# A linear-attention and expert layer on eight cores: 16 of 24 weight slabs split later, and the tail of each query chunk emitted one chunk later

**Profile.** The page is one execution under the profiler, slowest core; times in us unless marked ns, Lnnn a source line. Parts: engine busy times, 40 slices in busy tenths (PEclk is TensorE's granted clock), DMA queues, the critical chain, the costliest instruction groups (busy, mean ns, idle before and its releaser), DMA issues.

```text
span 6891.4 us, 62616 instructions; the slowest of 8 cores (6841.3 to 6891.4 us)
## 1 busy us (share of the span) xinstructions
PE 4961.7 (72%) x24588; PEld 2673.2 (39%) x24588; DVE 1288.6 (19%) x2703; ACT 1195.4 (17%) x1324; POOL 208.0 (3%) x380
## 2 busy tenths in 40 slices
PE   0000859789797849788794668688797948798896
PEld 0000435344444424444443334344444424444444
DVE  1112121211111121111112221211111121111112
ACT  1112343210101020100102443301101020101101
POOL 1000000000000000000000000000000000000000
PEclk9999979889797869789896788798898969798897
DMA  4545120212111021101112121111021121111021
GB/s 140 155 168 182 43 74 25 71 37 74 53 70 62 37 98 49 61 37 74 49 62 89 52 74 37 59 49 67 32 86 62 49 94 41 62 49 62 37 86 49
DMA packets 80281, 474.91 MB, mean 69 GB/s; under 512 B 8032, under 2 KB 8048, under 8 KB 36992
## 3 DMA queue, kind: packets, MB, share of 16 engines
q0 software_dynamic: 61568, 403.79, 16.4%
q1 hardware_dynamic: 18432, 67.12, 2.8%
HBM read 402.70 MB, written 67.11 MB: 68 GB/s over the span
## 4 chain that ended last, share of the span: by engine, by line
PE 70%; ACT 9%; DMA 8%; DVE 7%; issue 5%; DVEq 1%; POOL 0%; ACTq 0%; SPq 0%; POOLq 0%
PE pb L146 70%; ACT L146 5%; DMA acc<-wexp 3%; DVE wlo L146 1%; DVEq L146 1%; ACT whi L146 1%; DMA acc<-wqkvg 1%; DMA out<-xbuf 1%; DVE atile L146 1%; ACT xnh L146 1%; DMA xbuf<-x 1%; ACT qrelu L146 1%; DVE qcos L146 1%; DMA wlo<-scr_lo 1%; DVE qsin L146 1%
## 5 line engine op out<-in xcount | busy, mean ns | idle before, releaser
L146 ACT ACT_TABLE_LOAD x589 | 755.7, 1283 | 5641.8 <-PE pb L146 4444.3
L146 PE MATMUL pb<-whi,xnh 128*128 128x512 bf16 x5120 | 1230.9, 384 | 0.0
L146 PE MATMUL pb<-wlo,xnh 128*128 128x512 bf16 x5120 | 1213.9, 380 | 0.0
L146 PE MATMUL pb<-whi,xnl 128*128 128x512 bf16 x5120 | 1209.5, 379 | 0.0
L146 PE MATMUL pb<-ident,xnbuf 128*128 128x128 f32 x512 | 124.1, 424 | 1189.7 <-DVE xnbuf L146 927.7
L146 DVE SCALAR_TENSOR_TENSOR acc<-pb,masks,acc 128x512 f32<-128x512 f32 x512 | 384.7, 751 | 2261.3 <-PE pb L146 2261.3
L146 PEld LDWEIGHTS pb<-wlo,xnh 128*128 128x128 bf16 x5120 | 502.7, 98 | 610.1 <-issue 10.7
L146 PEld LDWEIGHTS pb<-whi,xnl 128*128 128x128 bf16 x5120 | 501.0, 98 | 604.1
L146 PEld LDWEIGHTS pb<-whi,xnh 128*128 128x128 bf16 x5120 | 506.2, 100 | 590.4 <-issue 22.7
L146 PEld LDWEIGHTS pb<-ident,xnbuf 128*128 128x128 f32 x512 | 100.3, 223 | 1213.7 <-issue 1213.7
L146 PE MATMUL pb<-kvn,qcos 64*128 64x65 f32 x512 | 144.3, 376 | 412.5 <-DVE qsin L146 412.5
(11 more groups left out here) (87 smaller groups left out, 3042.5 us busy)
## 6 DMA issues: line engine op xcount, KB each, us to landing
whi<-scr_hi POOLq DMA_DIRECT2D x144, 1024.0 KB, 6.3
wlo<-scr_lo POOLq DMA_DIRECT2D x144, 1024.0 KB, 8.5
xbuf<-x SPq DMA_DIRECT2D x96, 512.0 KB, 3.3
acc<-wexp POOLq DMA_DIRECT2D x16, 2048.0 KB, 13.1
scr_hi<-whi POOLq DMA_DIRECT2D x24, 1024.0 KB, 5.8
scr_lo<-wlo POOLq DMA_DIRECT2D x24, 1024.0 KB, 8.7
out<-xbuf SPq DMA_DIRECT2D x32, 512.0 KB, 2.9
acc<-wqkvg POOLq DMA_DIRECT2D x8, 1024.0 KB, 13.1
```

The costliest lines, as they stand in the source:

```text
L146: r = val(*a, **kw)
```

**Timings so far.**

| what | us |
|---|---|
| time, median of 2 runs (6891.55 to 6900.74) | 6896.15 |
| the profiled execution's own time | 6893.1 |
| its span, on the slowest of the 8 cores | 6891.4 |
| spans of the 8 cores | 6841.3 to 6891.4 |
| TensorE matmul busy (72% of the span) | 4961.7 |
| VectorE busy (19%) | 1288.6 |
| ScalarE busy (17%) | 1195.4 |
| ScalarE table loads, 589 of 1283 ns | 755.7 |
| GpSimd busy (3%), it issues the weights' transfers | 208.0 |

**Computes.**

```python
def attn(x):                              # 16 sequences x 2048 x 1024, 16 heads of 64
    q, k, v = split(x @ W_qkv + b_qkv)    # then per head
    cos_w = cos(pi / 2 * positions / L);  sin_w = sin(pi / 2 * positions / L)
    q, k = relu(q), relu(k)
    kv_cos = einsum('bhld,bhle->bhde', k * cos_w, v)
    kv_sin = einsum('bhld,bhle->bhde', k * sin_w, v)
    context = (q * cos_w) @ kv_cos + (q * sin_w) @ kv_sin
    norm = (q * cos_w) @ sum_l(k * cos_w) + (q * sin_w) @ sum_l(k * sin_w)
    return (context / (norm + 1e-4)) @ W_out + b_out

def ffn(x):                               # 8 experts, 1024 x 1024 each
    chosen = argmax(x @ gate_w.T)
    return x + one_hot(chosen) * (x @ expert_w[e].T)

xn = layernorm(x)
out = x + attn(xn) + ffn(xn)
```

**Modification.** Two things are changed. The code that splits a slab becomes a function. The first 8 slabs are split at the start as before, in two alternating buffers. The other 16 are emitted one at a time inside the normalization loops of the passes that take statistics, one in each chunk, all through the third pair of whi and wlo; the staging half of acc and the store's semaphore still alternate. And in a window the context, division, transpose and split of query chunk qc become a function that is emitted after the projection and the rotated queries of chunk qc + 1; the last one follows the loop. The moved code is unchanged, and cut here.

```diff
@@ -293,13 +293,12 @@
         NSLAB = len(slab_src)
         assert NSLAB == 24
 
-        for i in range(NSLAB):
-            slot = i % 2
-            stv = acc[:, slot * 4096:(slot + 1) * 4096]
+        def presplit_unit(i, slot):
+            stv = acc[:, (i % 2) * 4096:(i % 2) * 4096 + 4096]
 
             def gin(g, i=i, slot=slot, stv=stv):
                 wait_free(g, ("pstg", slot))
-                if i < 2:
+                if i < 2 or i == 8:
                     w(g, "t", t_b3)
                 for (dsub, c0, c1, srcv) in slab_src[i]:
                     ov = stv.rearrange("p (fc d) -> p fc d", d=dsub)[:, :, c0:c1]
@@ -327,16 +326,21 @@
             def gout(g, i=i, slot=slot, a_sp=a_sp, v_sp=v_sp):
                 w(g, "a", a_sp)
                 w(g, "v", v_sp)
-                inc(g.dma_start(out=scr_hi[i], in_=whi[slot][:]), "sq%d" % slot, 16)
-                inc(g.dma_start(out=scr_lo[i], in_=wlo[slot][:]), "sq%d" % slot, 16)
+                w(g, "sq%d" % (i % 2), C["sq%d" % (i % 2)])
+                inc(g.dma_start(out=scr_hi[i], in_=whi[slot][:]), "sq%d" % (i % 2), 16)
+                inc(g.dma_start(out=scr_lo[i], in_=wlo[slot][:]), "sq%d" % (i % 2), 16)
             blk.gpsimd(_wrap("g", gout))
-            scr_ready[i] = ("sq%d" % slot, C["sq%d" % slot])
-            set_free(("pstg", slot), "sq%d" % slot)
-            set_free(("whi", slot), "sq%d" % slot)
-            set_free(("wlo", slot), "sq%d" % slot)
-
-        free[("accrdy", 0)] = ("sq%d" % ((NSLAB - 1) % 2), C["sq%d" % ((NSLAB - 1) % 2)])
-        free[("accrdy", 1)] = ("sq%d" % ((NSLAB - 2) % 2), C["sq%d" % ((NSLAB - 2) % 2)])
+            scr_ready[i] = ("sq%d" % (i % 2), C["sq%d" % (i % 2)])
+            set_free(("pstg", slot), "sq%d" % (i % 2))
+            set_free(("whi", slot), "sq%d" % (i % 2))
+            set_free(("wlo", slot), "sq%d" % (i % 2))
+
+        for i in range(8):
+            presplit_unit(i, i % 2)
+        presplit_pending = list(range(8, 24))
+        free[("accrdy", 2)] = ("t", C["t"])
+
+        accrdy_keys = {}
 
 
     def emit_prep(blk, s, X, stats, with_acc):
@@ -428,12 +432,18 @@
                     if c == 0:
                         wait_free(v, ("accrdy", 0))
                         wait_free(v, ("accrdy", 1))
+                        wait_free(v, ("accrdy", 2))
                     v.tensor_add(acc[:, c * E:(c + 1) * E], xbuf[c % 2][:],
                                  xnbuf[c % 2][:])
                 inc(LAST["v"], "v")
             blk.vector(_wrap("v", vb))
             set_free(("xbuf", c % 2), "v")
             v_xn = C["v"]
+            if stats and presplit_pending:
+                presplit_unit(presplit_pending.pop(0), 2)
+                if not presplit_pending:
+                    free[("accrdy", 0)] = ("sq0", C["sq0"])
+                    free[("accrdy", 1)] = ("sq1", C["sq1"])
 
             for b in range(2):
                 def tb(t, c=c, b=b):
@@ -716,6 +726,96 @@
             blk.scalar(_wrap("a", atrig))
             a_trig = C["a"]
 
+            def attn_tail(qc, v_qcs):
+                    for hh in range(2):
+                        h = 2 * qc + hh
+                        cb = B_KV[hh]
+
+                        def tc(t, qc=qc, hh=hh, h=h, cb=cb, v_qcs=v_qcs):
+                            w(t, "v", v_qcs)
+                            wait_free(t, ("bank", cb))
+                            wait_free(t, ("kvnrdy", 0))
+                            kc = kvn if hh == 0 else kvn_sw
+                            ks = kvn_sw if hh == 0 else kvn
+                            b0 = hh * 64
+                            for ts in range(2):
+                                t.matmul(pb[cb][0:128, ts * 65:ts * 65 + 65],
+                                         qcos[qc % 2][b0:b0 + 64,
+                                                      ts * 128:(ts + 1) * 128],
+                                         kc[b0:b0 + 64, h * 65:h * 65 + 65],
+                                         start=True, stop=False)
+                                t.matmul(pb[cb][0:128, ts * 65:ts * 65 + 65],
+                                         qsin[qc % 2][b0:b0 + 64,
+                                                      ts * 128:(ts + 1) * 128],
+                                         ks[b0:b0 + 64, h * 65:h * 65 + 65],
+                                         start=False, stop=True)
+                            inc(LAST["t"], "t")
+                        blk.tensor(_wrap("t", tc))
+                        t_ctx = C["t"]
+                        if hh == 1:
+                            set_free(("qcs", qc % 2), "t")
+
...
+                        for ts in range(2):
+                            def va(v, cb=cb, hh=hh, ts=ts):
+                                if hh == 0:
+                                    wait_free(v, ("atile", ts))
+                                v.tensor_scalar_mul(
+                                    atile[ts][:, hh * 64:hh * 64 + 64],
+                                    pb[cb][:, ts * 65:ts * 65 + 64],
+                                    rcp4[:, hh * 4 + ts * 2:hh * 4 + ts * 2 + 1])
+                                inc(LAST["v"], "v")
+                            blk.vector(_wrap("v", va))
+                        free[("bank", cb)] = ("v", C["v"])
+
+                    v_atp = C["v"]
+                    patp = B_TR[qc % 2]
+                    for ts in range(2):
+                        def ta(t, ts=ts, patp=patp, v_atp=v_atp):
+                            w(t, "v", v_atp)
+                            if ts == 0:
+                                wait_free(t, ("bank", patp))
+                            t.transpose(pb[patp][0:128, ts * 128:(ts + 1) * 128],
+                                        atile[ts][:], ident[:])
+                            inc(LAST["t"], "t")
+                        blk.tensor(_wrap("t", ta))
+                        set_free(("atile", ts), "t")
+                    t_atp = C["t"]
+
...
+                    free[("attnfm_rdy", qc)] = ("v", C["v"])
+
+            prev_tail = None
             for qc in range(8):
                 pq = B_Q[qc % 2]
...
@@ -765,93 +865,10 @@
                 if qc == 7:
                     set_free(("trig", 0), "v")
 
-                for hh in range(2):
...
-                free[("attnfm_rdy", qc)] = ("v", C["v"])
+                if prev_tail is not None:
+                    attn_tail(*prev_tail)
+                prev_tail = (qc, v_qcs)
+            attn_tail(*prev_tail)
 
             so0_, so1_ = next_slot(), next_slot()
             on0, ov0 = stream_pair(blk, so0_, 6)
```

More of the change, by code:

```diff
@@ L717, in emit_p2compute, with vc, aatp, vatp @@
             a_trig = C["a"]
+            def attn_tail(qc, v_qcs):
[25 more added lines that the diff above has]
+                            set_free(("qcs", qc % 2), "t")
+                        def vc(v, hh=hh, cb=cb, t_ctx=t_ctx):
+                            w(v, "t", t_ctx)
+                            pv = pb[cb][:, 0:130].rearrange("p (ts u) -> p ts u", u=65)[
+                                :, :, 64:65]
+                            nv = nrm4[:, hh * 4:hh * 4 + 4].rearrange(
+                                "p (a u) -> p a u", u=2)[:, :, 0:1]
+                            v.tensor_scalar_add(nv, pv, AT_EPS)
+                            v.drain()
+                            v.reciprocal(rcp4[:, hh * 4:hh * 4 + 4].rearrange(
+                                "p (a u) -> p a u", u=2)[:, :, 0:1], nv)
+                            v.drain()
+                            inc(LAST["v"], "v")
+                        blk.vector(_wrap("v", vc))
+                        for ts in range(2):
[6 more added lines that the diff above has]
+                                    rcp4[:, hh * 4 + ts * 2:hh * 4 + ts * 2 + 1])
+                                inc(LAST["v"], "v")
+                            blk.vector(_wrap("v", va))
[13 more added lines that the diff above has]
+                    t_atp = C["t"]
+                    def aatp(a, qc=qc, patp=patp, t_atp=t_atp):
+                        w(a, "t", t_atp)
+                        wait_free(a, ("afm", qc))
+                        a.activation(out=afm_hi[:, qc * 256:(qc + 1) * 256],
+                                     in_=pb[patp][:, 0:256], func=AF.Copy)
+                        inc(LAST["a"], "a")
+                    blk.scalar(_wrap("a", aatp))
+                    a_afm = C["a"]
+                    def vatp(v, qc=qc, patp=patp, t_atp=t_atp, a_afm=a_afm):
+                        w(v, "t", t_atp)
+                        w(v, "a", a_afm)
+                        v.tensor_sub(afm_lo[:, qc * 256:(qc + 1) * 256],
+                                     pb[patp][:, 0:256],
+                                     afm_hi[:, qc * 256:(qc + 1) * 256])
+                        inc(LAST["v"], "v")
+                    blk.vector(_wrap("v", vatp))
+                    set_free(("bank", patp), "v")
```

(8 more changed lines are left out.)

**Effect.** Change in run time: -5.4%.

The kernel after takes 6578.98 us in the median of 11 runs (6510.12 to 6678.53); the kernel before, run on the same chips, takes 6923.25 in the median of 10. In part of the runs of both the cores of one die had a lower granted clock than the other die's; without those the ratio of after to before is 0.9457, with a 95% interval of 0.9396 to 0.9517. Of 6896 us that is 374 us less (6896 x 0.0543).

A forecast was written before the change was run, and what follows sets the result against it. The prediction held that TensorE's work bounds the time in neither place: its waits do in the query chunks, slab transfers in the pre-split. 6896 − 272 + 28 = 6652 us, predicted as 6650; range 6540 to 6760.

The forecast's parts named there:

- The step that said a deferred tail shortens the gap between two projections from 7.6 to 5.6 us: Query chunks: context matmuls run while ScalarE and VectorE make rotated queries, saving 17 us a window, 272 in all.
- The step that priced the moved slabs at 34 us each, 25.2 and the store's 8.7, and so the pre-split at 28 us slower: Normalization loops: a single buffer stops store and next load overlapping; 16 slabs cost 542 us against 404 removed; net roughly +28.
- the forecast's +28: Pre-split: predicted net us added, after 404 removed at the front, 542 returned in the loops, and smaller terms.
- The other terms of that sum: Normalization loops: about 50 of each 96 us hidden, an early load saving about 13 each, first weights adding about 8 each.
- The strongest way to the other side: Normalization loops: interleaved slabs take 50 us each, chained by strict queues, adding 256 more, ending near 6910; slower had chance 0.05.
- The remark that a denser stage would have a higher granted clock: Query stage: a higher granted clock in the denser stage would give more gain; no size given.
- the pre-split's term: Slabs moved from the start into two normalization loops: roughly 28 us slower, net.

**Why the forecast held, and where its sizes were off.**

The main cause: TensorE no longer waits for the rotated queries (the products of a chunk's relu with the cosine and sine) in the query chunks. Before, each of 128 chunks had a wait of 3.22 us for them (412.5 us in all) and then one of 1.52 for the divided context (195.2 us); after, the context matmuls of the previous chunk stand in the first wait, and one wait of 3.18 us a chunk is left. So the context matmuls have left the chain too: from one projection to the next it was 3.2 us of wait, 2.6 of context, 1.5 of wait and 0.5 of transposes, 7.8 in all; now it is 5.5, and the context matmuls run while ScalarE and VectorE make the next rotated queries. With the deferred tail alone, all slabs split at the start, the kernel took 0.949 of the time before (0.940 to 0.958), against 0.9457 (0.9396 to 0.9517) for the whole change; with the wait put back and all else kept, the windows of 8 chunks went from 78.6 to 94.7 us, of 99.3 before.

*The step that said a deferred tail shortens the gap between two projections from 7.6 to 5.6 us* was right in its mechanism. The gap after is what the forecast said it would be made of: ScalarE's table load and relu, the two products, then VectorE's stretch from nrm to the transposes. Its size, 17 us a window and 272 in all, was short of the measured 20.7 and 331. The forecast took one chunk for all: the mean gap before was 7.82 us (62.6 a window, not 60.8), which is 1.8 of the missing 3.6 us. The gaps after are 43.9 a window, and 43.7 were forecast. The rest, 2.0, is in the eight projections, which the forecast left as they were: most of it in the second of a window, which now follows the first at once and takes 2.8 us, as the first does, where it took 4.6 behind a gap. The output projections behind the windows lost 19 us more on core 2, about 11 on the mean of the cores, which the forecast did not have.

*The step that priced the moved slabs at 34 us each, 25.2 and the store's 8.7, and so the pre-split at 28 us slower*, failed. It took the load for a fixed time. When the load must wait for the store it no longer runs beside it, and it takes 9 to 10 us, not 13; the store is shorter too (6.2 us alone at the start, about 8 in the loops). So a slab takes 28.6 to 29.1 us in the loops, and 27.4 with one buffer and no rows between. Sixteen times the 5 us too many are about 80, as much as the 75 between the forecast's +28 and the -47 that the stages of core 2 show (-34 on the mean of the cores). The other terms of that sum were nearly right: the wait for the first weights was 13 us in each loop, not 8. The pre-split alone gave a ratio of 0.9924 (0.9875 to 0.9972), which is a gain of some 50 us: most of the 272 that the start lost came back, in the second loop (139) and in the two passes of matmuls over k and v (42 and 44), each of which now begins with a wait of 39 us for the last slab and its weights.

*The strongest way to the other side, interleaved slabs of 50 us because the strict queues of three engines chain them to each chunk*, did not come: the chunk's work fits into the slab's transfers, and delays it by 1.2 to 1.7 us.

*The remark that a denser stage would have a higher granted clock* was borne out on the context matmuls, 1.77 us a chunk instead of 2.56, but that is not where the time came from. In the kernel after they end some 3 us before the transposes can begin, and the transposes wait for ScalarE and VectorE; faster context matmuls only lengthen that wait. TensorE's busy time is 114 us less on the slowest cores (4961.7 and 4848.1), and it would be wrong to read that as a third of the gain. Of it, the 2.0 us a window of the projections, 32 in all, stand in the chain.

The median, 6579 us, lies inside the range of 6540 to 6760, 71 under the forecast 6650; by the ratio the 6896 us of before become 6522, 128 under it and 18 under the range. The errors all point the same way: on core 2 59 us in the query windows, 75 in the pre-split, 19 in the output projections. That the time fell inside the range does not speak for the pre-split's term, whose sign was wrong: it is too small in the sum to show.

**What to carry to other kernels.**

When an engine that takes its work in order waits twice in a loop for a chain through other engines, emit the independent half of the previous round into the first wait; the groups' idle columns say beforehand how much there is (412.5 us here, of which 212 came back in the next wait), and a version that keeps the new order but waits as before shows whether that was the reason. What then bounds the loop is the chain itself, so the next thing to look at is its length. And when a change takes a transfer out of another's company, do not carry its old duration over: 13 us beside two stores were 9 to 10 alone, which turned the sign of a term.

**What the runs showed of the hardware.**

The granted clock followed the work with a lag, so that its full level fell on a wait. Stretches of one chunk in the kernel with the wait put back, core 3 (us, busy time of PE, PEld, DVE, ACT and POOL, granted clock, share and GB/s of the transfers): the projection, the wait, the context matmuls.

```profile
1478.80:1483.80 5.00, 5.00 (x26) 3.44 (x24) 0.42 (x1) 1.67 (x2) 0.00 (x0) 0.54 0.00 2
1483.80:1487.00 3.20, 0.04 (x1) 0.00 (x0) 0.76 (x2) 1.76 (x2) 0.00 (x0) 0.97 0.00 0
1487.00:1489.80 2.80, 2.77 (x16) 2.70 (x16) 0.45 (x3) 0.00 (x0) 0.00 (x0) 0.50 0.00 0
```

The projection ran at a mean of 0.54, the wait had 0.97, and the matmuls behind it 0.50, which is the level of 1.2 GHz. In the kernel before, on core 2, the same three stretches of a chunk had 0.50, 0.99 and 0.58. Without the wait, in the kernel after on core 2 (projection, context matmuls, wait):

```profile
1477.00:1481.70 4.70, 4.70 (x26) 3.28 (x24) 0.42 (x1) 1.67 (x2) 0.00 (x0) 0.57 0.00 0
1481.70:1483.30 1.60, 1.60 (x17) 1.47 (x16) 0.00 (x0) 1.36 (x2) 0.00 (x0) 1.00 0.00 0
1483.30:1486.70 3.40, 0.03 (x1) 0.00 (x0) 2.18 (x10) 0.40 (x1) 0.00 (x0) 0.67 0.00 0
```

the context matmuls had 1.00, the level of 2.4 GHz. With the wait put back, that level had been granted to an idle engine; here the context matmuls run in it, and the fall comes in the wait behind them (0.67). The Trainium skill, in TensorE: Matmul & The Clock Gate, section "HAM oscillation — how this bites in real kernels", tells of a kernel whose every group of matmuls starts throttled after its wait for data; the chunk shown last agrees: its projection, behind the wait and the transposes, had 0.50 from 1477 to 1478 us.

The chain that now bounds a query chunk begins with ScalarE's table load of 1.28 us ahead of each relu. The Trainium skill, in ScalarE: Activation LUTs, section "Table sets: the hidden batching unit", lists relu and copy among the functions that are in every set, so that by it the two could share one load. This trace does not show that: each relu and each copy of a chunk has a load of its own ahead of it (in all 589 loads of 1283 ns for 735 activations, before and after). No run here took one away.

A 2048 KB load that ran beside the 2 stores of the slab before it took 12.9 us, and 9.9 when it waited for them at the start, 9.2 and 9.3 in the two loops (medians on core 2). The second of the two stores landed 7.5 us after its issue beside such a load, and 6.2 without one at the start.
